# Own keys of an adjacency tile added at its compare, zeros from the second q buffer, rounded parts multiplied first

## The edit

Four things. (1) The own keys of tile t are added right before tile t is compared; before, those of tile t+2 were added there. (2) The zeros that fill the cell table are sent from the q buffer of the second group, and ScalarE waits for that transfer ahead of the second group instead of ahead of the first. (3) In each chunk all products of rounded parts come first, then the products with the rests; the first chunk waits for each part when it needs it, and no longer for all ahead of its first matmul. (4) The sums of the last group's counts stand at chunk 83 in place of 79, the item sums four chunks later, and in GpSimd's queue the scatter of the last group but one stands behind the last split of x.

```diff
-        SUMS = {10 * (n + 1) + (4 if n + 1 < NG else -1): n for n in range(NG)}
-        PAST = {82: 0, 83: 1, 85: 2, 86: 3, 88: 4, 89: 5}
-        PAST_READ = {83: 0, 84: 1, 86: 2, 87: 3, 89: 4, 90: 5}
+        SUMS = {10 * (n + 1) + (4 if n + 1 < NG else 3): n for n in range(NG)}
+        PAST = {86: 0, 87: 1, 89: 2, 90: 3, 92: 4, 93: 5}
+        PAST_READ = {87: 0, 88: 1, 90: 2, 91: 3, 93: 4, 94: 5}
...
                         sp.dma_start(cell_tab[n * (DUMP // 4):(n + 1) * (DUMP // 4), :].rearrange("(p f) a -> p (f a)", p=P),
-                                     q[0][:, :, :, :].rearrange("p t c q -> p (t c q)")[:, 0:FILL // 2]).then_inc(zeros_out, 16)
+                                     q[1][:, :, :, :].rearrange("p t c q -> p (t c q)")[:, 0:FILL // 2]).then_inc(zeros_out, 16)
...
-            pool.memset(q[0][:, :, :, :], 0.0).then_inc(zeroed, 1)
+            pool.memset(q[1][:, :, :, :], 0.0).then_inc(zeroed, 1)
...
             for g in range(2, NG):
                 load(g)
-                if g == NG - 1:
-                    scatter(g - 1)
                 split(g)
                 if g < NG - 1:
                     scatter(g - 2)
                 if g == NG - 2:
                     scatter(g - 1)
-            scatter(NG - 1)
+            for n in range(NG - 2, NG):
+                scatter(n)
...
-            TERMS = [(i, l, k) for i in range(CD) for l, k in PASSES]
+            TERMS = [(i, l, k) for l, k in PASSES for i in range(CD)]
...
-                pe.wait_ge(x_low_done, g + 1)
+                if g:
+                    pe.wait_ge(x_low_done, g + 1)
                 for c in range(CD):
                     chunk(g * CHUNKS + c)
                     if g == 0 and c == 0:
-                        pe.wait_ge(w_low_done, 1)
+                        pe.wait_ge(x_high_done, 1)
+                        pe.wait_ge(w_high_done, 1)
                     if g or c >= 2:
                         pe.wait_ge(q_done, g * CD + c - 1)
                     for i, l, k in TERMS:
+                        if g == 0 and c == 0 and i == 0:
+                            if l:
+                                pe.wait_ge(x_low_done, 1)
+                            if k:
+                                pe.wait_ge(w_low_done, 1)
...
             act.wait_ge(zeroed, 1 + 2 * HP)
-            act.wait_ge(zeros_out, 16 * 4)
...
+                if g == 1:
+                    act.wait_ge(zeros_out, 16 * 4)
                 for c in range(CD):
...
-            add_own(0)
-            add_own(1)
             for t in range(2):
-                add_own(t + 2)
+                add_own(t)
                 pack(t)
...
                     t = n * TQ + i
-                    if 2 <= t < T - 2:
-                        add_own(t + 2)
                     if t >= 2:
+                        add_own(t)
                         pack(t)
```

## The program it belongs to

```python
mask = adj.astype(jnp.float32) + jnp.eye(n, dtype=jnp.float32)
q = (h @ Wq.T + bq).reshape(n, N_HEADS, D_K)
k = (h @ Wk.T + bk).reshape(n, N_HEADS, D_K)
v = (h @ Wv.T + bv).reshape(n, N_HEADS, D_K)
scores = jnp.einsum('nhd,mhd->hnm', q, k) / jnp.sqrt(jnp.float32(D_K))
scores = jnp.where(mask[None, :, :] == 0, jnp.float32(-1000000000.0), scores)
attn = jax.nn.softmax(scores, axis=-1)
ctx = jnp.einsum('hnm,mhd->nhd', attn, v).reshape(n, D_MODEL)
h1 = _layer_norm(h + ctx @ Wo.T + bo, ln1_g, ln1_b)
ff = jax.nn.relu(h1 @ W1.T + b1) @ W2.T + b2
return _layer_norm(h1 + ff, ln2_g, ln2_b)
```

## Where the time went without the edit

| what | value |
|---|---|
| median of 3 runs | 2112.94 us (2107.49 to 2113.93) |
| the profiled execution | 2108.57 us, span 2106.8 us |
| mean granted clock of TensorE | 0.954 of full speed |
| busy share of the span | PE 90%, PEld 75%, VectorE 62%, ScalarE 45%, GpSimd 23% |
| bytes moved | 336.57 MB, mean 160 GB/s |

### Profiler output for the unedited kernel

One profiled execution on the slowest core, in us unless ns is written; L12 is line 12 of the kernel. 1 busy time (PEld: TensorE's weight loads), 2 busy tenths in 40 slices (PEclk: granted clock), 3 DMA queues, 4 the chain that ended last, 5 costly groups with the idle time before them and its releaser, 6 DMA issues. The chain is left out here.

```text
span 2106.8 us, 53819 instructions
## 1 busy us (share of the span) xinstructions
PE 1902.6 (90%) x17562; PEld 1581.8 (75%) x17562; DVE 1305.3 (62%) x3147; ACT 956.4 (45%) x2209; POOL 482.3 (23%) x594
## 2 busy tenths in 40 slices
PE   4978876648999999999999939999999999999997
PEld 3766664426777777777777728888888888888886
DVE  6666765636777777777777755555555555555553
ACT  2212111236777777777777833222222223333232
POOL 0143243034444444444444400000000000000000
PEclk8989888869999999999999969999999999999999
DMA  9878885479888789887777410100000000000000
GB/s 344 304 286 294 320 293 156 157 260 326 266 276 270 238 255 288 263 248 241 239 228 213 137 44 21 31 31 30 30 30 30 30 30 30 30 30 30 30 10 21
DMA packets 176722, 336.57 MB, mean 160 GB/s; under 512 B 52979, under 2 KB 115827, under 8 KB 167968
## 3 DMA queue, kind: packets, MB, share of 16 engines
q0 software_dynamic: 51904, 152.23, 22.8%
q1 hardware_dynamic: 108240, 148.78, 21.5%
q10 hardware_dynamic: 16528, 34.92, 4.6%
HBM read 327.67 MB, written 60.10 MB: 184 GB/s over the span
## 5 line engine op out<-in xcount | busy, mean ns | idle before, releaser
L786 POOL DMA_INDIRECT kv<-kv_tab,att_rec x334 | 335.9, 1006 | 332.7 <-PE att_o_ps L879 137.2
L1187 PE MATMUL ff_hid_ps<-ff_hT,ff_high 128*128 128x256 f32 x2048 | 371.5, 283 | 1.7 <-DVE ff_hT L1336 1.7
L1187 PEld LDWEIGHTS ff_hid_ps<-ff_hT,ff_high 128*128 128x128 f32 x2048 | 321.3, 190 | 9.4 <-DVE ff_hT L1336 2.1
L1265 ACT ACTIVATE it_tile<-ff_hid_ps,ff_b 128x256 f32<-128x256 f32 x256 | 107.4, 471 | 477.2 <-PE ff_hid_ps L1187 477.2
L1203 PE MATMUL ff_w_ps<-ff_high,ff_hid 128*128 128x512 f32 x1024 | 323.1, 396 | 0.0
L907 ACT ACTIVATE att_kT<-att_tr_ps 128x512 f32<-128x512 f32 x330 | 200.6, 608 | 195.3 <-PE att_tr_ps L832 195.3
L1187 PE MATMUL ff_hid_ps<-ff_hT,rest_w1T 128*128 128x256 f32 x1024 | 288.6, 282 | 0.0
L1384 DVE TENSOR_TENSOR ff_hid<-it_tile,ff_hid 128x512 fp32r<-128x512 f32 x128 | 88.6, 692 | 287.1 <-ACT ff_hid L1268 281.9
L832 PE MATMUL att_tr_ps<-att_ident,kv 128*128 128x128 f32 x1320 | 215.8, 286 | 53.4 <-DMA kv<-kv_tab,att_rec 49.4
L920 ACT ACTIVATE att_s<-att_s_ps,att_negm 128x256 f32<-128x256 f32 x652 | 259.1, 509 | 0.0
L984 DVE TENSOR_REDUCE att_gmax<-att_s_ps 128x4 f32<-128x1024 f32 x164 | 200.6, 1223 | 67.9 <-ACT att_s L920 44.9
(11 more groups left out here) (202 smaller groups left out, 2779.4 us busy)
## 6 DMA issues: line engine op xcount, KB each, us to landing
qkv_adj<-in_adj_tab SPq DMA_DIRECT2D x64, 1024.0 KB, 7.3
att_qT<-q_tab SPq DMA_DIRECT2D x165, 128.0 KB
ctx_items<-att_orun SPq DMA_DIRECT2D x162, 130.0 KB
kv_tab<-qkv_kv ACTq DMA_DIRECT2D x8, 2056.0 KB, 11.7
ff_cx<-ctx_items SPq DMA_DIRECT2D x64, 130.0 KB, 2.7
q_tab<-qkv_q ACTq DMA_DIRECT2D x8, 1024.0 KB, 11.7
it_reset<-in_x SPq DMA_DIRECT2D x16, 512.0 KB, 3.4
out_rows<-ff_h SPq DMA_DIRECT2D x16, 512.0 KB, 2.8
```

The costliest lines, as they stand in the source:

```text
L786: return pool.indirect_dma_start(out=out, out_offset=None, in_=src, in_offset=bass.IndirectOffsetOnAxis(ap=index.bitcast(U32), axis=0), ** ...
L1187: mm = pe.matmul(hid_ps[:, n % 2, j * RF:(j + 1) * RF], part(1, k)[:, i, f * P:(f + 1) * P], hT[l][:, i, :], start=(i, l, k) == todo[0], s ...
L1265: ins = act.activation(raw[n % 2][:, cols], hid_ps[:, n % 2, cols], ACT.Relu, bias=b1[:, f:f + 1])
```

## Timing with the edit

Faster: a run takes 2.7% less time than it did.

The kernel after the change takes 2053.53 us (median of 4 runs, 2050.98 to 2054.98) against 2110.22 us for the kernel before in the same series: a ratio of 0.973, 95% interval 0.971 to 0.976, some 57 us less. Attention and feed-forward keep their length; all of it comes from the first stage. The first transposition of attention shows that.

A forecast was written before the change was run, and what follows sets the result against it. The prediction took the adjacency stream, held to two loads under way, to bound the first stage. Its terms summed to 25 us saved, perhaps 28 with less TensorE work at the end, giving 2086 us, range 2066 to 2103 us.

The forecast's parts named there:

- the own keys two tiles ahead: Adjacency loads, first 443 us: four buffers exist, but adding tile t+2's keys before comparing tile t leaves two loads under way.
- the main term: Adjacency stream, 80 to 330 us: four loads under way give about 320 GB/s in place of 289, saving some 25 us.
- I expect the stream to meet the bandwidth, not VectorE: Adjacency stream after the change: bandwidth becomes its limit, since VectorE's per-tile work gains only one short wait; no size given.
- TensorE's earlier start and its freed first eviction: Start of the first stage: beginning sooner, without the wait for zeros, is swallowed by later waits for counts; no gain.
- TensorE's tail: End of the first stage: 13 chunks left instead of 17, 12 us less, raising the saving from 25 to perhaps 28 us.
- the way from the last count to the decode: After 342.4 us: scatters, cell read back and VectorE's 28.2 us idle stretch keep their length and move forward with the stream.
- The rival: Adjacency loads share a limit more in flight do not raise; extra waits add some 5 us, 2118 us; slower given 0.05.

## Looking back

### Why the direction was right and the size too small

The main cause of the measured 57 us: the own keys of a tile are now added right before that tile's compare, so up to four adjacency loads may be under way in place of two, and the stream of 102.1 MB up to the last count runs at 352 GB/s in place of 299. The last count comes at 290.8 us in place of 342.3, 51.5 us earlier, and all that follows moves with it. Adding the own keys at the compare, with nothing else changed, gave 2053.96 us, the whole gain; the change without it gave 2104.66 us; the change with only two of the four buffers in use gave 2107.88 us, with three 2067.81 us.

The prediction was 2086 us, in a range from 2066 to 2103 us. Point by point:

- That the own keys two tiles ahead leave at most two loads under way was right. With four buffers and the own keys ahead, and with two buffers and the own keys at the compare, a load must land in the same interval, between the compares of a tile and of the second one behind it; the two kernels came out at 2104.66 and 2107.88 us.
- The step that failed was the size of the main term, the rate of the loads and the stretch over which it counts. The prediction took about 320 GB/s in place of 289 over 250 us from 80 us on, which gave 25 us of the 27 forecast. The two kernels from 80 to 280 us, before and then after (length, busy us of PE, PEld, DVE, ACT and POOL, granted clock, DMA share, GB/s):

```profile
80.00:280.00 200.00, 168.89 (x686) 130.18 (x684) 140.69 (x318) 43.24 (x77) 72.50 (x45) 0.91 0.83 303
```

```profile
80.00:280.00 200.00, 182.93 (x765) 140.49 (x764) 171.97 (x396) 46.01 (x85) 93.58 (x58) 0.98 0.97 356
```

  Both rates of the sum were too low. The 289 is the mean of the three slowest of the five stretches of 40 us here, and 303 the mean of all; from 303, the expected 320 would have saved only 13 us, so the low start hid a part of the error. The rate that came was 356. It accounts for the stretch between the counts: from the first counts to the last it took 278.6 us before and 235.7 us after, a ratio of 0.85, and 303/356 is 0.85. The other 8.6 us were won ahead of the first counts (63.7 us before, 55.1 after), which come before 80 us, where the sum held nothing; from 40 to 80 us the rate rose from 310 to 420 GB/s.
- The estimate of 320 leaned on one stretch of 40 us at 339 GB/s with a share of 0.93, as if that were nearly all there is. But VectorE waited 9.1 us for loads in that stretch too. The windows of the kernel before had a higher rate, from 20 to 40 us:

```profile
20.00:40.00 20.00, 5.27 (x21) 3.99 (x20) 11.17 (x21) 4.40 (x6) 0.00 (x0) 0.66 1.03 381
```

  From this line, 102.1 MB at 381 GB/s take 268 us, a last count some 74 us earlier. From the same profile VectorE's side gives another limit: it waited 89.1 us for loads in all, and it can win no more from them than that. The measured 51.5 us lie under both.
- "I expect the stream to meet the bandwidth, not VectorE" is half right. From 160 to 240 us of the kernel after VectorE is busy 73.8 of 80 us and waits 0.4 us for loads, while the DMA share is 0.98 and 1.02. With one of VectorE's operations on each tile done twice, 27 us of work more, its waits for loads fell from 23.4 to 3.3 us and the last count moved by 11.0 us: the two limits are nearly level.
- That TensorE's earlier start and its freed first eviction would bring nothing was right. With the own keys alone TensorE kept its 14.3 us wait at the start and waited 15.5 us at the last counts, and the time was the same as with the whole change. The reason given, that waits for counts swallow them, is not what the kernel after shows: there these waits fell from 60.0 to 4.8 us, and VectorE and the loads set the pace. The later place of the sums was to save 12 us of TensorE's tail, and 3 us of that were put into the sum. No run shows them as a gain: from the last count to attention's first transposition it is 97.4 us in place of 100.7, but with the own keys alone, where that way is 101.8 us, the last count comes 4.2 us sooner and attention starts at the same time.
- That the way from the last count to the decode keeps its length was nearly right: VectorE's idle stretch ahead of the decode was 28.2 us before and is 30.6 us after.
- The rival, a limit that more loads in flight do not raise, was wrong: the rate rose from 299 to 352 GB/s. A load takes 11.2 us to land in place of 7.3, 1.5 times as long, but on average some 1.8 times as many are under way, as an estimate from these times (1.4 and 2.5).

### What to carry to other kernels

In effect a ring of buffers is as deep as the distance from the operation that frees a buffer to the first operation that waits for its next load. Whoever touches a later tile ahead of the operation that frees an earlier one takes that many buffers out of the ring; count the loads under way by that distance and not by the buffers. When such a wait goes, estimate the most that it can bring by two sums, the bytes at the best rate that any stretch of the trace shows and the waits of the engine behind them, and not by the rate of an average stretch; and start the sum where the waits start. The first of the two is no strict bound and hangs on the stretch that is taken: here it was 381 GB/s from 20 to 40 us of the kernel before, and the kernel after reached 420 from 40 to 80 us.

### What the runs showed of the hardware

One core moved 420 GB/s for 40 us, from 40 to 80 us of the kernel after, at a share of 1.02:

```profile
40.00:80.00 40.00, 40.00 (x170) 30.91 (x169) 32.08 (x67) 10.55 (x20) 5.40 (x2) 1.00 1.02 420
```

The Trainium skill, HBM Reference, Specifications (TRN2), gives about 425 GB/s for a core that streams alone and some 358 GB/s as each core's share when both of a pair stream; this trace, of a core alone, agrees with the first.

A long operation of GpSimd held up one of VectorE here. In the kernel after, the timeline of VectorE and then that of GpSimd, near 192 us:

```profile
191.95 5.54 DVE L477 TENSOR_SCALAR qkv_flag<-qkv_adj 128x2048 uint8<-128x2048 int32 x1
...
199.02 1.23 DVE L477 TENSOR_SCALAR qkv_flag<-qkv_adj 128x2048 uint8<-128x2048 int32 x1
```

```profile
191.82 4.59 POOL L263 TENSOR_TENSOR qkv_x_low<-qkv_x,qkv_x_high 128x2048 fp32r<-128x2048 f32 x1 [17.17 <-ACT qkv_x_high L365]
```

The compare that takes 1.23 us took 5.54 us when it began inside GpSimd's subtraction; it ended 1.1 us behind it. There are six such subtractions, and beside each of them an operation of VectorE, or a pair, took 3.7 to 5.5 us in place of 0.4 to 1.2 us, some 25 us in sum. The Trainium skill, SBUF — State Buffer, Who interferes with whom, says that a VectorE operation in a mode that uses two ports shares a pair of them with GpSimd, that whoever issues first has the pair for the whole instruction, and that the other is fully blocked meanwhile. These two lines agree with it, if the compare runs in such a mode, which the trace does not show. What the six stops cost the kernel was not tried.
